# Writing out the loop over pairs of tiles in a gated cross-attention kernel

## What was changed

All four engines that use `pipeline` get their slots as straight code, from the first pair to the last; addresses and semaphore values are constants everywhere, and `hold` is then a plain wait. The order and the operands of the operations stay. The loops that load x and store the result (on SyncE) stay loops.

```diff
 def pipeline(eng, slot, start, last, begin, end):
 
-    for i in range(start, begin):
-        for u in range(2):
-            slot(i, u)
-    with eng.Fori(begin, end) as i:
-        for u in range(2):
-            slot(i, u)
-    for i in range(end, last):
+    for i in range(start, last):
         for u in range(2):
             slot(i, u)
...
 FIRST, LAST = -3, IT + 1
-BEGIN, END = 3, IT - 3
+BEGIN, END = IT + 1, IT + 1
```

## The computation

```python
# x [4, 1024, 256], ctx_1024 [4, 77, 256]; 16 heads of 16, top 64 of the 77 keys
x = x + tanh(g_xattn[0]) * xattn(layernorm(x), ctx_1024, ctx_1024, mask, 64, ...)
x = x + tanh(g_ffn[0]) * ffn(layernorm(x), ...)

def xattn(q, k, v, mask, topk, ...):
    scores = where(mask, einsum('bhqd,bhkd->bhqk', qh, kh) / sqrt(16), neg)
    vals, idx = top_k(scores, topk)            # the other 13 keys get no weight
    ctx = einsum('bhqk,bhkd->bhqd', softmax(only the top 64), vh)
    return ctx @ wo_w.T + wo_b

def ffn(x, ...):                               # a gated recurrence over the 4 batches
    def step(c, xt):
        ft = sigmoid(xt @ wf.T + c @ uf.T + bf)
        it = sigmoid(xt @ wi.T + c @ ui.T + bi)
        gt = tanh(xt @ wc.T + c @ uc.T + bc)
        return ft * c + it * gt, None
    c_final, _ = scan(step, c0, x)
    return tanh(x @ wo.T + c_final @ uo.T + bo)
```

## The kernel as it stood

| | |
|---|---|
| Median of 3 runs | 532.48 us (532.1 to 532.86) |
| Span of the profiled execution | 530.0 us |
| VectorE (DVE) busy | 497.1 us, 94% |
| TensorE (PE) busy | 464.1 us, 88% |
| GpSimd (POOL) busy | 317.5 us, 60% |
| ScalarE (ACT) busy | 291.0 us, 55% |
| Instructions profiled | 13444 |

### Its profile

The page is one execution under the profiler, slowest core; times in us unless marked ns, Lnnn a source line. Parts: engine busy times, 40 slices in busy tenths (PEclk is TensorE's granted clock), DMA queues, the critical chain, the costliest instruction groups (busy, mean ns, idle before and its releaser), DMA issues.

```text
span 530.0 us, 13444 instructions
## 1 busy us (share of the span) xinstructions
PE 464.1 (88%) x3196; PEld 410.8 (78%) x3196; DVE 497.1 (94%) x3421; ACT 291.0 (55%) x575; POOL 317.5 (60%) x411
## 2 busy tenths in 40 slices
PE   6776689898989898989899898989898989889960
PEld 4544568797979797978889797979797989788960
DVE  2699999999999999999999999999999999996677
ACT  2335445564665556565756564665656565636552
POOL 4594944484757667583847484757667564625744
PEclk9877778999999999999999999999999999979995
DMA  8422100000000000000000000000000000000224
GB/s 279 135 82 80 41 1 1 2 2 2 0 0 0 0 0 0 0 0 0 0 0 0 0 0 0 0 0 0 0 0 2 2 1 2 1 1 1 81 80 158
DMA packets 12702, 12.64 MB, mean 24 GB/s; under 512 B 1024, under 2 KB 12544, under 8 KB 12672
## 3 DMA queue, kind: packets, MB, share of 16 engines
q1 hardware_dynamic: 12672, 12.29, 7.3%
HBM read 8.10 MB, written 4.19 MB: 23 GB/s over the span
## 4 chain that ended last, share of the span: by engine, by line
DVE 76%; PE 10%; issue 9%; ACT 1%; POOL 1%; DVEq 1%; DMA 1%; SPq 1%; ACTq 0%; POOLq 0%
DVE top L483 25%; DVE neg L489 20%; DVE kept L489 19%; DVE negmin L529 3%; PE s_ps L889 2%; PE g_ps L889 2%; DVE xres L505 2%; DVE xres L597 2%; PE c_ps L1037 1%; DVE rden L545 1%; PE c_ps L1007 1%; DVE st L515 1%; DMA brow<-brows_dram 1%; DVE st L551 1%; PE pt_ps L858 1%
## 5 line engine op out<-in xcount | busy, mean ns | idle before, releaser
L483 DVE MAX8 top<-neg 128x8 f32<-128x77 f32 x1024 | 151.9, 224 | 0.0
L489 DVE MATCH_REPLACE8 neg<-top,neg 128x77 f32<-128x77 f32 x512 | 107.4, 224 | 0.0
L345 POOL TENSOR_TENSOR neg<-neg,negmin 128x1232 f32<-128x1232 f32 x32 | 72.0, 2251 | 58.7 <-DVE negmin L529 58.7
L489 DVE MATCH_REPLACE8 kept<-top,neg 128x77 f32<-128x77 f32 x512 | 106.9, 223 | 0.0
L1007 PE MATMUL c_ps<-vbd,probT 128*128 (+4 forms) x640 | 77.5, 276 | 0.0
L1007 PEld LDWEIGHTS c_ps<-vbd,probT 128*128 128x128 f32 (+1 forms) x640 | 76.5, 194 | 0.7
L939 PE MATMUL s_ps<-kbd,qT 128*128 (+3 forms) x256 | 73.7, 431 | 0.0
L321 POOL TENSOR_SCALAR ve<-mv 128x1 f32<-128x1 f32 x64 | 17.4, 271 | 89.0 <-DVE mv L521 78.8
L644 ACT ACTIVATE probT<-pt_ps,escale 128x512 f32<-128x512 f32 x64 | 44.1, 693 | 37.9 <-PE pt_ps L858 37.9
L939 PEld LDWEIGHTS s_ps<-kbd,qT 128*128 128x128 f32 x256 | 44.5, 196 | 20.6 <-issue 14.3
L694 ACT ACTIVATE kept<-kept 128x1232 f32<-128x1232 f32 x32 | 39.4, 1231 | 26.0 <-DVE kept L489 25.9
(11 more groups left out here) (164 smaller groups left out, 1181.0 us busy)
## 6 DMA issues: line engine op xcount, KB each, us to landing
xres<-x_dram SPq DMA_DIRECT2D x16, 256.0 KB, 2.7
out_dram<-xres SPq DMA_DIRECT2D x16, 256.0 KB, 2.2
hpre<-w_ffn_dram SPq DMA_DIRECT2D x1, 2048.0 KB, 10.2
hpre<-w_attn_dram SPq DMA_DIRECT2D x1, 512.0 KB, 3.9
wa<-w_attn_dram SPq DMA_DIRECT2D x1, 512.0 KB, 5.2
brow<-brows_dram SPq DMA_DIRECT2D x1, 384.0 KB, 4.0
hpre<-ctxT_dram SPq DMA_DIRECT2D x1, 308.0 KB, 3.1
hpre<-mask_dram SPq DMA_DIRECT2D x1, 38.5 KB, 3.5
```

The lines of the kernel that those rows point to most:

```text
L345: nc.gpsimd.tensor_tensor(neg[:, v], neg[:, v], negmin[:, v].rearrange("p (h o) -> p h o", o=1) .broadcast_to([P, H, NK]), ALU.add).then_i ...
L483: done = nc.vector.max(top[:, h], neg[:, u, h])
L489: done = nc.vector.match_replace(dst[:, u, h], top[:, h], neg[:, u, h], -BIG)
```

## A guess before measuring

VectorE was taken to bound the kernel, busy through all of the loop. Removing the loop's register work saves 1.6 us over 21 tiles, with no stall for code: 532.5 - 1.6 = 530.9 us, between 529.7 and 532.4.

## On the chip

New time over old: 0.9962, so close to no change.

| | before | written out |
|---|---|---|
| Median of 13 runs each | 532.60 us | 531.26 us |
| Ratio of the runs, 95% interval | 1 | 0.9962 (0.9949 to 0.9974) |
| Span of the profiled execution | 530.0 us | 528.1 us |
| Instructions profiled | 13444 | 11900 |
| Instruction bytes brought in | 0.35 MB | 0.75 MB |

The change is 0.38% faster (0.26 to 0.51%), about 2 us. The means of the runs, 532.77 and 530.80 us, say the same; the medians lie only 1.34 us apart. 530.9 us had been forecast, with a range of 529.7 to 532.4; the measured median is 531.26.

What follows compares the result with a forecast made beforehand.

Steps and rivals of the forecast that it cites:

- VectorE's stream sets the pace: In the loop, VectorE is busy 28.40 of 28.40 us per pair of tiles, so only its own stream moves the end.
- the other engines' slack: In the loop, the next engine, TensorE, is busy 26.87 us per pair, leaving 1.5 us of slack.
- The size, from the straight code ahead of the loop: Middle 21 tiles: 298.16 us would become 296.5 at the straight code's 14.12 us each, saving 1.6 us.
- longer code would not stall: In the middle, code would be fetched at 1 to 2 GB/s without VectorE pausing, as in the straight stretches.
- The other side that was named: In the middle, code fetches stall VectorE some 0.4 us per pair, giving about 535 us; chance of slower 0.11.
- What in the loop costs it: VectorE's loop: per-pair addresses, waits against registers, semaphore increments and the branch together cost the 1.6 us saved.

## Review

### Why the prediction was right

**That VectorE's stream sets the pace: right.** The prediction said that VectorE is busy through all of the loop, and that the other engines' slack, 1.5 us or more in a pair of tiles, keeps them out of the sum. With VectorE alone written out the time was 0.9968 of the kernel before (0.9954 to 0.9982); with the three others written out and VectorE's loop kept it was 0.9998 (0.9985 to 1.0011).

**The size, from the straight code ahead of the loop: right.** The loop's price was read as the 298.16 us that 21 tiles took, less 21 times the 14.12 us that one takes where the old kernel has it as straight code, which gives 1.6 us. Measured between the same two marks: 298.16 us before, 296.47 written out, 1.69 us (20 of the 21 tiles are the loop's; the first is straight code in both). The time fell by 0.38% (0.26 to 0.51%), where 1.6 of 532.5 is 0.30%; the median came to 531.26 us where 530.9 had been forecast. What lies beyond the 1.69 us can't be told from the differences of 1 to 2 us between executions of one kernel.

**That longer code would not stall: right.** The prediction took it from the straight stretches of the kernel before, in which code comes in at 1 to 2 GB/s and VectorE does not pause. Written out, 0.75 MB come in place of 0.35, at that rate, and VectorE is busy for 296.47 of 296.47 us. The other side that was named, a stall of 0.4 us per pair, did not come. A stall for code was seen only where a branch goes back to code that is no longer there: with two pairs in a turn of VectorE's loop the one run took 550.69 us beside 532.17, and VectorE stood idle for about 2 us after each of the four branches.

**What in the loop costs it: right in sum, too wide in cause.** The prediction put the 1.6 us down to addresses, waits against registers, increments and the branch together. The main cause of the measured gain is a single register operation, 0.08 us in each of the loop's 20 tiles. VectorE's sequencer, which takes in its instructions, works out in the loop the value of one wait (for TensorE's transposes) in a register operation of 45 ns. In the program it stands between the operation `mv` (a layer norm's mean and variance) and the tile's second round of MATCH_REPLACE8. Just ahead of it the sequencer has had to wait for VectorE's own statistics, so it is hardly ahead of VectorE there, and VectorE has only short operations left: from the product `ctxn` (attention, divided by its sum) to the first MATCH_REPLACE8 of the round it takes 0.50 us in place of 0.42. With that wait left out of the loop, and everything else of it kept (addresses in registers, the other waits, the increments, the branch), the tile fell from 14.20 to 14.12 us and the kernel took 0.9962 of the time before, as much as the change gives. With another wait put in its place, whose value stood in a register already, the tile was 14.12 us too, so it is the operation and not the wait. With the same wait and operation moved ahead of the second 16 MAX8, so that nothing was removed, the tile was again 14.12 us, so it is the place too. The loop's other register operations (30 at the same line, and those at others), its increments and its branch cost VectorE nothing that can be seen.

The Trainium skill, in "Perfetto Trace Analysis", section "Sequencer Loop", says that an engine's sequencer pushes the engine's instructions into a queue, where they wait, and carries out control instructions itself. This case's trace agrees: the register operations stand as pieces of VectorE's sequencer, 40 to 52 ns each, apart from its operations, and the sequencer runs ahead of these. What such an operation costs here goes with how far ahead it stands. The operation moved ahead of the MAX8 is done 2.3 us before VectorE comes to them, and costs nothing. At the costly place the sequencer passes the wait for the statistics 0.04 us after these end, and needs 0.223 us from there to the next wait with the register operation between, 0.147 without; the 0.08 us of a tile are this difference.

### What to carry to other kernels

A kernel whose head and tail are straight code carries the price of its loop in its own trace: what the same tile takes in the loop less what it takes outside, times the number of tiles. Before a loop is written out, look in the chain for register operations right behind a wait for the engine's own last result, where only short operations follow. Dropping one wait there gave all that writing out gave here, with less than half of the instruction bytes, and moving it gave the same tile. A loop body should not be doubled to save branches without a look at the instruction queues: here the branches cost nothing, and with two pairs in a turn of VectorE's loop each tile took 0.85 us more.

### What was not expected of the hardware

- VectorE's code of one pair of tiles stayed over all ten turns (instruction traffic 0 GB/s in the middle); that of two pairs did not, and each of four branches back cost about 2 us of idle time at once; with what followed, the 20 tiles took 17 us more ((406.00 - 105.07) - (387.99 - 104.04)).
- The loop's semaphore increments, put into straight code from the first pair to the last, cost nothing in 17 of 20 tiles of the middle, but 1.4 us from the first minimum to the seventh (80.73 against 79.31 us); why there was not found out.
- Executions of the same kernel differ by 1 to 2 us in the head. In one tile there VectorE waits for TensorE or not: 15.18 us from minimum to minimum in the kernel before, in an execution where TensorE's granted clock was 0.66 of full speed in that stretch (full speed being 2.4 GHz, the lower level 1.2), and 14.10 us at 0.88 in the one written out. It does not go with the code: the loop without the one wait showed 14.13 us in one execution and 15.18 in another, at 0.88 and 0.66. So the tile of the middle, not the span of one execution, was the measure here.
